# x1 kept in DRAM, turned block by block on VectorE, and last sums added in the output by accumulating transfers

**Profile.** One profiled execution on the slowest core, in us unless ns is written; L12 is line 12 of the kernel. 1 busy time (PEld: TensorE's weight loads), 2 busy tenths in 40 slices (PEclk: granted clock), 3 DMA queues, 4 the chain that ended last, 5 costly groups with the idle time before them and its releaser, 6 DMA issues.

```text
span 1075.9 us, 13466 instructions
## 1 busy us (share of the span) xinstructions
PE 1019.2 (95%) x5168; PEld 854.8 (79%) x5168; DVE 627.7 (58%) x808; ACT 342.9 (32%) x549; POOL 172.9 (16%) x220
## 2 busy tenths in 40 slices
PE   0899999999999999999889999999999999999976
PEld 0778888778888888888788888888888888888854
DVE  8876677877647475444774533533433433556686
ACT  1443232333333242311541212212212212324554
POOL 4500103223131310000030100100110010111122
PEclk9999999999999999999999999999999999999996
DMA  3677234354354432130131301211211211311122
GB/s 107 217 251 262 77 124 98 86 138 104 107 116 114 104 69 95 40 118 1 59 115 52 118 30 40 100 39 40 88 49 31 96 49 29 90 53 54 40 69 79
DMA packets 93278, 95.38 MB, mean 89 GB/s; under 512 B 58098, under 2 KB 66482, under 8 KB 93106
## 3 DMA queue, kind: packets, MB, share of 16 engines
q1 hardware_dynamic: 85938, 70.66, 21.7%
q0 software_dynamic: 7296, 24.12, 7.6%
HBM read 77.84 MB, written 16.92 MB: 88 GB/s over the span
## 4 chain that ended last, share of the span: by engine, by line
PE 89%; DVE 8%; issue 1%; ACT 1%; DMA 0%; DVEq 0%
PE ps_g L199 18%; PE ps_g L200 18%; PE ps_g L201 18%; PE ps_d L199 10%; PE ps_d L200 10%; PE ps_d L201 10%; PE ps_g L793 2%; PE ps_d L1054 1%; PE ps_g L1086 1%; PE ps_g L791 1%; DVE theta L1598 1%; DVE tmp L1601 1%; DVE acc L2201 0%; DVE a_both L1698 0%; PE ps_g L1071 0%
## 5 line engine op out<-in xcount | busy, mean ns | idle before, releaser
L199 PE MATMUL ps_g<-a_both,gu_hi 128*128 128x512 f32 x544 | 213.5, 392 | 3.3 <-DVE a_both L1734 2.3
L200 PE MATMUL ps_g<-a_both,gu_hi 128*128 128x512 f32 x544 | 212.5, 391 | 0.0
L201 PE MATMUL ps_g<-a_both,gu_lo 128*128 128x512 f32 x544 | 212.0, 390 | 0.0
L199 PEld LDWEIGHTS ps_g<-a_both,gu_hi 128*128 128x128 f32 x544 | 102.5, 188 | 22.6 <-DVE a_both L1734 2.4
L201 PEld LDWEIGHTS ps_g<-a_both,gu_lo 128*128 128x128 f32 x544 | 102.3, 188 | 21.9
L2099 DVE TENSOR_TENSOR s_act<-s_act,ps_g 128x512 f32<-128x512 f32 x44 | 30.3, 689 | 150.9 <-PE ps_g L201 149.0
L200 PEld LDWEIGHTS ps_g<-a_both,gu_hi 128*128 128x128 f32 x544 | 102.4, 188 | 17.9
L419 POOL DMA_INDIRECT by_batch<-in_tab_t,rows_t x64 | 69.8, 1090 | 209.8 <-DMA by_chunk<-by_batch 200.8
L419 POOL DMA_INDIRECT lr_raw<-in_tab_l,rows x40 | 38.6, 964 | 307.3 <-DVE b_lo L2119 289.1
L1423 ACT ACTIVATE h_hi<-s_act 128x512 fp32r<-128x512 f32 x44 | 27.8, 631 | 150.8 <-DVE s_act L2099 150.8
L1417 ACT ACTIVATE s_act<-ps_g 128x512 f32<-128x512 f32 x43 | 25.7, 597 | 141.8 <-PE ps_g L201 141.8
(11 more groups left out here) (310 smaller groups left out, 2180.5 us busy)
## 6 DMA issues: line engine op xcount, KB each, us to landing
raw<-in_w SPq DMA_DIRECT2D x25, 768.0 KB, 5.7
toep_hi<-krev_hi SPq DMA_DIRECT2D x12, 512.0 KB, 6.2
toep_lo<-krev_lo SPq DMA_DIRECT2D x12, 512.0 KB, 7.4
by_chunk<-by_batch SPq DMA_DIRECT2D x64, 96.0 KB, 2.1
ad_raw<-by_chunk SPq DMA_DIRECT2D x24, 256.0 KB, 3.0
acc<-in_x_t SPq DMA_DIRECT2D x4, 1024.0 KB, 10.8
by_group<-by_batch SPq DMA_DIRECT2D x64, 64.0 KB, 1.7
ar_raw<-by_group SPq DMA_DIRECT2D x8, 512.0 KB, 4.0
```

Source lines behind the costliest of these rows:

```text
L199: pe.matmul(out_ap, st_hi, mv_hi, start=start, stop=False, skip_group_check=skip)
L200: pe.matmul(out_ap, st_hi, mv_lo, start=False, stop=False, skip_group_check=skip)
L201: return pe.matmul(out_ap, st_lo, mv_hi, start=False, stop=stop, skip_group_check=skip)
```

**Starting point.**

| what | before |
|---|---|
| median of three runs | 1077.81 us |
| the profiled execution: its own time | 1077.73 us |
| the profiled execution: span | 1075.9 us |
| TensorE (PE) busy | 1019.2 us, 95% |
| VectorE (DVE) busy | 627.7 us, 58% |
| ScalarE (ACT) busy | 342.9 us, 32% |
| GpSimd (POOL) busy | 172.9 us, 16% |
| chain of waits: share of TensorE | 89% |
| chain of waits: share of VectorE | 8% |
| hardware queue of SyncE: packets, MB | 85938, 70.66 |

**Reference program.**

```python
x = x + L0_ffn(L0_cond(x))         # a long convolution, masked by length; then a gated FFN, 512 -> 1792 -> 512
x = x + L1_ffn(L1_cond(x))         # below; the x added here is called x1

def L1_cond(x):                    # gated FFN 512 -> 1376 -> 512, with a rank-16 LoRA chosen for each batch entry
    gate = x @ W_gate.T + lora(x, A_gate, B_gate)
    up   = x @ W_up.T   + lora(x, A_up, B_up)
    act  = silu(gate) * up
    return act @ W_down.T + lora(act, A_down, B_down)

def L1_ffn(v):
    vn = rms_norm(v)               # each row by its root mean square
    vq = int8 rounding of vn, scaled by the row's largest absolute value
    y  = vq @ ternary(W).T + b
    return v + gelu(y)             # so the output is x1 + v + gelu(y)
```

**Change tried.** x1b, the float32 x1 in [channel, row] form, is stored to DRAM (x1_kept) in four transfers of 1 MB between the last loads of the LoRA projections. In each of the 16 tiles of the loop over full chunks a piece of 128 channels x 512 rows is loaded, turned by one VectorE transpose in blocks of 32 x 32, and stored by four transfers of 128-byte rows to its place in the output. `x_rows`, its identity and `with_x` go. `fresh` now writes its sum back to z and not into a buffer of its own, and the waits on that buffer go. The finished row blocks are added to the output by accumulating transfers, which GpSimd issues in order with its own adds. The orders of VectorE, ScalarE and TensorE in the last chunk are adapted.

```diff
+        x1_kept = nc.dram_tensor("x1_kept", (P, KB, TOK), F32, kind="Internal").ap()
...
+            x_piece = sb("x_piece", [P, 2, TT])
...
                     sp.dma_start(raw[:, f].rearrange("p a n -> p (a n)"), w1[2 - f]).then_inc(s_raw0[f], 16)
-                for g in range(3, NG):
+                def keep_x1(k):
+
+                    sp.wait_ge(s_evk, 3)
+                    sp.wait_ge(s_ev, M1)
+                    sp.dma_start(x1_kept[:, k], x1b[:, k]).then_inc(x_out, 16)
+
+                projection_rows(3)
+                for g in range(4, NG):
                     projection_rows(g)
+                    keep_x1(g - 4)
...
+                def turned_piece(c, t):
+
+                    n = c * NT + (t + 1 - NT * (NC0 + 1))
+                    sp.wait_ge(x_tr, n)
+                    with nc.allow_non_contiguous_dma(reason="blocks of 32 channels"):
+                        for i in range(KB):
+                            sp.dma_start(o_blocks[t, :, :, bass.ds(c * P + (32 * i - P * (NC0 + 1)), 32)],
+                                         x_piece[32 * i:32 * i + 32, 1].rearrange("r (j c) -> r j c", c=32)).then_inc(x_out, 16)
+
+                sp.wait_ge(c_al, NG)
                 with sp.Fori(NC0 + 1, CL) as c:
                     for f in range(2):
                         sp.wait_ge(s_wlg[f], c + f)
                         sp.wait_ge(s_wld[f], c + f)
                         sp.dma_start(raw[:, f].rearrange("p a n -> p (a n)"),
                                      w1[bass.ds(c * 2 + (2 + f - 2 * NC0), 1)].rearrange("a p n -> p (a n)")).then_inc(s_raw0[f], 16)
-                    for t in range(1, NT + 1):
-                        down_rows(bass.ds(c + (t // NT - NC0), 1), c * NT + (t - M1), t % NT)
+                    for t in range(NT):
+                        sp.wait_ge(x_out, c * (64 * NT) + 64 * (t + 1 - NT * (NC0 + 1)))
+                        sp.dma_start(x_piece[:, 0], x1_kept[:, bass.ds(c - (NC0 + 1), 1), t * TT:(t + 1) * TT]
+                                     .rearrange("p a n -> p (a n)")).then_inc(x_in, 16)
+                        down_rows(bass.ds(c + ((t + 1) // NT - NC0), 1), c * NT + (t + 1 - M1), (t + 1) % NT)
+                        turned_piece(c, t)
...
-                for s in range(NSUB):
-                    wait_whole(sp, s)
-                    sp.dma_start(o_rows[s * P:(s + 1) * P, :], z[:, s]).then_inc(e_out, 16)
-                sp.wait_ge(e_out, 16 * NSUB)
...
-                def whole(t):
-
-                    for s in range(4 * t, 4 * t + 4):
-                        if s in ON_VECTOR:
-                            continue
-                        pool.wait_ge(e_gb, s + 1)
-                        pool.wait_ge(e_zx, 2 * t + 1 + s % 4 // 2)
-                        pool.tensor_tensor(z[:, s], z[:, s], y_row(s), ALU.add).then_inc(e_op, 1)
+                def whole(subtiles):
+
+                    for s in subtiles:
+                        if s not in ON_VECTOR:
+                            pool.wait_ge(e_gb, s + 1)
+                            pool.tensor_tensor(z[:, s], z[:, s], y_row(s), ALU.add).then_inc(e_op, 1)
+                        wait_whole(pool, s)
+                        pool.dma_start(o_rows[s * P:(s + 1) * P, :], z[:, s], accum_op=ALU.add).then_inc(e_out, 16)
 
                 pool.wait_ge(s_wlg[1], CL + 1)
                 pool.wait_ge(s_wld[1], CL + 1)
...
                     if t:
                         pool.wait_ge(q_bd, t)
                         lora_down_rows(t)
-                    if t >= 2:
-                        whole(t - 2)
-                for t in range(2, NT):
-                    whole(t)
+                    if t == 2:
+                        pool.wait_ge(x_out, 16 * KB + 64 * PIECES)
+                        whole(range(3))
+                whole(range(3, NSUB))
+                pool.wait_ge(e_out, 16 * NSUB)
 
...
-                def x_rows(t, half):
-
-                    pe.wait_ge(s_id, 6)
-                    pe.wait_ge(e_zf, t + 1)
-                    for s in range(4 * t + 2 * half, 4 * t + 2 * half + 2):
-                        rows_s = slice(s * P, (s + 1) * P)
-                        for a in (a_hi, a_lo):
-                            for k in range(KB):
-                                last = pe.matmul(ps_d[:, s % 4, k * P:(k + 1) * P], a[:, k, rows_s], ident_r[:],
-                                                 start=(a is a_hi and k == 0), stop=(a is a_lo), skip_group_check=True)
-                        last.then_inc(e_xt, 1)
 
...
                     if t == 3:
-                        product(4 * t - 8)
-                        product(4 * t - 7)
-                    if t + 1 < NT:
+                        product(4)
+                        product(5)
+                    else:
                         gate_0(t + 1)
                     if t == 2:
                         pe.wait_ge(e_wq, KB)
-                        product(4 * t - 8)
-                    if t:
-                        x_rows(t - 1, 0)
-                    if t == 2:
-                        product(4 * t - 7)
-                    if t == 3:
-                        product(4 * t - 6)
+                        product(0)
+                        product(1)
                     if t + 1 < NT:
                         up_0(t + 1)
-                    if t:
-                        x_rows(t - 1, 1)
                     if t == 2:
-                        product(4 * t - 6)
-                    if t == 3:
-                        product(4 * t - 5)
+                        product(2)
                     down_part(0, CL, t, m, True)
                     if t == 2:
-                        product(4 * t - 5)
+                        product(3)
+                    if t == 3:
+                        product(6)
+                        product(7)
                     down_part(1, CL, t, m, False).then_inc(s_d[1], 1)
-                    pe.wait_ge(r_adl, RL + t + 1)
                     lora_hidden(((0, 0), (1, 1)), m, RL + t)
                 quantised(2)
                 lora_rows(3)
                 for s in range(8, 12):
                     product(s)
-                x_rows(3, 0)
                 quantised(3)
-                x_rows(3, 1)
                 for s in range(12, NSUB):
...
+                    dve.wait_ge(x_out, 16 * KB)
...
                             if f == 0:
                                 down_rows(r)
+                                dve.wait_ge(x_in, c * (16 * NT) + 16 * (t + 1 - NT * (NC0 + 1)))
+                                dve.transpose(x_piece[:, 1], x_piece[:, 0]).then_inc(x_tr, 1)
                             if last_tile:
...
                 def fresh(t):
 
                     dve.wait_ge(q_bd, t + 1)
-                    if t in (1, 2):
-                        dve.wait_ge(e_qb, 4 * t)
-                    elif t == 3:
-                        dve.wait_ge(e_qm, 4 * t)
-                    dve.tensor_tensor(zf, z[:, 4 * t:4 * t + 4], ps_d[:], ALU.add).then_inc(e_zf, 1)
+                    zt = z[:, 4 * t:4 * t + 4]
+                    dve.tensor_tensor(zt, zt, ps_d[:], ALU.add).then_inc(e_zf, 1)
 
                 def largest(t):
 
                     dve.wait_ge(e_zf, t + 1)
-                    dve.tensor_reduce(am[:, 4 * t:4 * t + 4], zf, AX.X, ALU.max,
+                    dve.tensor_reduce(am[:, 4 * t:4 * t + 4], z[:, 4 * t:4 * t + 4], AX.X, ALU.max,
                                       apply_absolute_value=True).then_inc(e_am, 1)
-
-                def with_x(t, half):
-
-                    dve.wait_ge(e_xt, 4 * t + 2 * half + 2)
-                    at = slice(2 * half, 2 * half + 2)
-                    dve.tensor_tensor(z[:, 4 * t + 2 * half:4 * t + 2 * half + 2], zf[:, at], ps_d[:, at],
-                                      ALU.add).then_inc(e_zx, 1)
 
...
-                    if t:
-                        largest(t - 1)
+                        logits(1)
                     if t == 3:
+                        whole(3)
                         logits(4)
                         logits(5)
                     if t:
-                        with_x(t - 1, 0)
-                    if t == 2:
-                        logits(1)
-                    if t == 3:
-                        whole(3)
-                        logits(6)
-                        with_x(t - 1, 1)
+                        largest(t - 1)
                     if t:
                         factors(t - 1)
                     if t + 1 < NT:
                         up(0, m + 1)
-                    if t in (1, 2):
-                        with_x(t - 1, 1)
                     if t == 2:
                         logits(2)
                     bd_split(t)
-                    if t in (1, 2):
+                    if t == 3:
+                        logits(6)
+                        logits(7)
+                    if t:
                         for i in range(4):
                             quantise(t - 1, i)
```

(71 more changed lines are left out.)

**Estimate beforehand.** TensorE, 95% busy, was taken to bound the kernel: 1077.8 - 12 (turning) + 1 (tail) + 4 (x1 stores) + 2 (first pieces) = 1072.8, with some of the 4 hidden 1071.5 us, range 1064 to 1081.

**Outcome.** Run time stayed within half a per cent, up by 0.37%.

The kernel after the change takes 1082.59 us (median of 14 runs, 1079.65 to 1085.04), the kernel before beside it 1078.06 us (14 runs, 1074.22 to 1082.14). The ratio is 1.0037, 95% interval 1.0024 to 1.0050: slower by 4.0 us (2.6 to 5.4), where 6.3 us faster was predicted, and outside the range.

A forecast was written before the change was run, and what follows sets the result against it.

The forecast's parts named there:

- 12 us saved on the first three tiles: Last chunk, first three tiles: removing the matmuls that turn x1 frees about 11.9 us of TensorE, counted as 12 us saved.
- a tail that loses 1 us: Last tile to the end: 2 us gained from removed turning against 3 us for GpSimd's output transfers, so 1 us lost.
- The gain: Tail: removing the last tile's two turning batches frees 7.5 us, of which 2 us is left as gain.
- The cost: Tail: GpSimd issues transfers in order between its adds, and the last reads, adds and writes: plus 3 us.
- The order of VectorE (logits behind the scale factors): Last tile: its first logits come behind its scale factors and the products wait, leaving 2 us of the 7.5 freed.
- 4 us for the stores of x1 in the projections: Last projection loads: four 1 MB stores in SyncE's queue make the last projection groups come about 4 us later.
- the turning stays off the path in the full chunks: Full chunks: a 256 KB piece takes under 10 us, one wanted per tile, sums 20.6 us apart; 2 us lost in all.
- late first pieces: Full chunks: each chunk's first piece, behind two 768 KB weight loads, may hold VectorE, 2 us in all.
- The way to slower that the prediction named: Tail: accumulating transfers land so slowly and hold GpSimd so long that it grows 15 us, to 1086 us; slower: 0.13.
- a deduction: Last projection loads: some of the 4 us is hidden, taking the forecast sum from 1072.8 to 1071.5 us.

The follow-up runs named there:

- the whole middle part: Kernel after the change without x1's stores to DRAM and the loading, turning and storing of pieces; accumulating transfers stay, output lacks x1: 1081.70 us, ratio 1.0036.
- variants: Kernel after the change with plain SyncE stores (0.9953), plain GpSimd stores (0.9988), no x1 stores or pieces (1.0036), or GpSimd's work held later (0.9983), ratios to before.

**Why the prediction was wrong.**

**The main cause.** The forecast gain did not come because taking the turning of x1 out of the last chunk is worth 10.1 us, while the accumulating transfers that GpSimd now issues cost 11.2 us of the same stretch. With plain stores by SyncE instead of them (x1 left out, 1072.3 us in all) the part from the first sum of the last chunk to the end took 101.2 us; it took 111.3 us before the change and 112.4 us after it, where the prediction's terms make it some 100. Half of the cost lies ahead of the last tile's sum (5.2 us), half behind it (6.05 us). Of the 4.0 us by which the kernel became slower this is only 1.1 us; the rest lies ahead of that sum and is open (below).

**Step that failed: 12 us saved on the first three tiles.** The prediction took the union of the matmuls that turn x1 there as saved time, since TensorE bounds the kernel. Saved were 2.2 us (81.47 to 79.29 us between the first and the last tile's sum). Two things were missing. First, GpSimd's adds and issues meet VectorE's work in time: four roundings of the third tile took 5.04 us instead of 1.42, those of the second tile 3.01 instead of 1.43, and one weight split 3.02 instead of 1.22. VectorE's own order then hands the delay on to the last tile's LoRA rows. With GpSimd's work only moved to a later time, nothing taken out, the roundings of the third tile took 1.42 us and the stretch 73.83 us: at least 5.5 us were lost to that collision. The Trainium skill, in "SBUF — State Buffer", section "SBUF: two separate sides", says that VectorE and GpSimd share one pair of ports under an exclusive lock, taken by VectorE's two-port modes or, against a GpSimd instruction that reads SBUF, by its instructions with two SBUF inputs, and that the loser waits out the other's instruction. The trace agrees for the roundings (0.42 us alone, up to 2.25 us beside GpSimd) and for the split with its two SBUF inputs, while VectorE's instructions that add the bias to a product in PSUM kept 0.73 to 0.75 us, beside GpSimd's work too. Second, even with GpSimd's work moved the stretch gave only 7.6 us (81.47 less 73.83) of the 12. Of the 4.4 us that are missing, 0.9 us is a longer wait of TensorE for VectorE ahead of the last tile's transposes (2.3 us instead of 1.4), and 1.6 us is the last tile's LoRA rows, 4.7 us from their first matmul to the sum behind them instead of 3.05, with the granted clock at 0.80 and 0.85 in these 5 us windows where it had been 1.00: TensorE, with less to do, had been idle just before. The other 1.9 us were not traced; in part they are what is left of the collision, since one split took 3.03 us instead of 0.69 beside a moved add.

**Mis-sized: a tail that loses 1 us.** It lost 3.3 us (29.86 to 33.15 us behind the last tile's sum). The gain was about right: 2 us were left for it, and with SyncE's plain stores the tail took 27.10 us, 2.8 us less. The cost was put at 3 us for GpSimd's order and the slower last transfer, and it was 6.05 us: 2.9 us for issue on GpSimd in order, and 3.2 us for accumulating, which the prediction had as one slow transfer. They form a queue: the accumulating transfers keep the DMA engines busy 0.97 of the last 15 us at 135 GB/s, so the last ones wait for those ahead (the last seven land after 4.7 us in the median, where the quickest of all took 3.8). The order of VectorE (logits behind the scale factors) cost no more than was foreseen.

**Too high: 4 us for the stores of x1 in the projections.** From the first split of projection weights to the last split of LoRA rows VectorE took 35.54 us before and 35.54 us after; the loads came later (ScalarE waited 3.6 us for them instead of 1.4), but TensorE had enough queued work. From that first split to the first sum of the last chunk both traces of before take 443.2 us, and those of after 443.4 and 443.3. Without the whole middle part the kernel took 1081.7 us, against 1082.6 with it; the interval, 0.3 to 7.5 us above before, leaves room for 2 or 3 us.

**Right: the turning stays off the path in the full chunks.** It was forecast that loading, turning and storing a piece in each tile holds nothing up but for 2 us. The sixteen sums of the loop span 309.1 us in both traces. A transpose took 704 ns, a piece's four stores landed 2.4 us after issue; of the 2 us allowed for late first pieces VectorE lost 1.3 us, at a place where TensorE did not wait.

**The way to slower that the prediction named** had the right agent, accumulating transfers that land slowly and hold GpSimd, but looked for 15 us in the tail alone; nearly half of their 11.2 us lies ahead of it, most of that as a hold on VectorE.

**What stays open.** There are two traces of the kernel before and two of the kernel after. From the first sum of the last chunk to the end, the change made the first pair 1.1 us longer and the second 1.4 us, while the timed difference is 4.0 us (2.6 to 5.4). The remainder lies ahead of that sum, 0.8 us and 3.0 us in the two pairs, where every trace of the changed kernel and its variants is longer than the first of before (by 0.8 to 4.0 us; the second of before is by 1.0). In both traces of after nearly all of the excess is there before the first projection weights are split, ahead of anything that the change added. It does not look like chance alone: in every variant too, the timed difference to before is 2 to 5 us worse than the part behind the first sum makes it, even without the stores and pieces, which are therefore not shown to be the cause. It goes with a lower granted clock. In five of the six traces of the changed kernel and its variants the clock dips where both traces of before read 1.00, at places that differ. Over whole timed runs its mean is 0.980 in the median of the 19 runs of after (0.978 to 0.986) and 0.988 in that of 55 runs of before; six of those 55 read 0.977 to 0.982, and took 1082 to 1088 us. The fall of the clock in the last chunk is only part of this, as the first trace of after has that fall and reads 0.986. What else lowers it was not found. The prediction had, after a deduction, 4.7 us ahead of that sum, near the 3 us or so that the timed kernel has there; that is luck, since in the traces the time is not at its terms, the stores of x1 and the late pieces. What is settled is why the forecast gain did not come, not the last 3 us of the loss.

**What to carry to other kernels.**

Before work is moved to GpSimd, lay its adds and its transfer issues over VectorE's timeline: a short rounding or split that lies on the chain can be held for several times its own length. Moving that work to later moments, in the third tile to one at which VectorE waited, gave 5.5 us back here, though in the second tile a moved add then held another split. An accumulating transfer is no free add: here it stood in GpSimd's order between its adds, and a run of them at the end filled the DMA engines (0.97 busy at 135 GB/s) where plain stores moved as much at 0.37. The union of matmuls taken out of an engine that is 95% busy is an upper bound on the gain where, as in a last chunk, a second engine is close behind.

**What the runs showed of the hardware.**

- A float32 to bfloat16 rounding of 128x512 on VectorE took 0.42 us alone and up to 2.25 us while GpSimd added or issued transfers; a float32 difference of 128x1024 with both inputs in SBUF 1.22 and 3.02 us.
- A 256 KB accumulating transfer from SBUF to DRAM landed after 4.0 us, a plain one from the same queue after 2.3 us, one from SyncE's queue after 2.0 us. GpSimd spent 0.94 us to issue an accumulating one, 0.56 us for a plain one. The Trainium skill, in "DMA: Bandwidth & Descriptors", section "SWDGE vs HWDGE vs iDMA", gives accumulation to GpSimd's queue alone; no run here tried it from another.
- The granted clock fell to 0.60 to 0.64 between 525 and 530 us in three of eight traces, all of variants, and stood at 1.00 in the others, though the stores that the change adds come only behind that stretch. Those three reached the first sum of the last chunk 2.4 to 4.0 us later than the first trace of before. A fourth, whose clock dipped between 60 and 80 us instead (0.91), reached it 4.0 us later.
